# Weight splits at a chunk turn ahead of the expert tiles, first activation splits at later steps, expert rows added during the product

### What does this kernel compute?

```python
x = x + xattn(layernorm(x), ctx)                 # x 8x224x2048, ctx 8x750x2048
def xattn(q, k):  e = softmax(q @ k.T); return e @ k
h = layernorm(x)
base = h @ base_w.T + base_b                     # 2048 -> 2048
hidden, logits = h @ A.T, h @ router_w.T         # R = 64, E = 16
topw, topi = top_k(softmax(logits), 2); topw /= sum(topw) + 1e-6
combine = sum(one_hot(topi, 16) * topw, over the two)
delta = einsum('bse,bsr,eor->bso', combine, hidden, B)
x = x + base + delta * 0.5
```

### What does the change do?

Three edits, beside moving four transposes of the last activations one step later. The first activation tile is split behind value blocks 12, 13, 14 and 16 instead of 9 to 12. In the last visit of a chunk, the first pair of weights of the next one is split ahead of the expert tiles, and the next four pairs behind the product rows of the last expert tile, ahead of the split of the next expert matrix. In g >= 28 the two expert rows are added to the residual while TensorE still multiplies (`add_rows`), and `finish` adds the accumulator last; the load of the next expert rows then waits for those additions (`y_step`).

```diff
--- before.py
+++ after.py
@@ -51,7 +51,7 @@
 LN1_AT = (9, 10)
 QT_AT = (13, 14, 16, 17)
 FIRST_W_AT = (15, 17, 19, 21, 22)
-FIRST_A_AT = (9, 10, 11, 12)
+FIRST_A_AT = (12, 13, 14, 16)
 
 
 def build_identity(pool, ident, sem):
@@ -445,7 +445,7 @@
         def rows_of(t):
             return P if t < FULL else REST
 
-        X2T_TAIL_AT = (2, 5, 8, 11)
+        X2T_TAIL_AT = (3, 6, 9, 12)
         HID_TAIL_AT, HN_TAIL_AT = 1, 6
         HR_AT, ROUTE_AT, COUNT_AT, PLACE_AT, SCATTER_AT = 3, 4, 6, 6, (6, 7, 8, 9)
         Y_FIRST_AT = 11
@@ -625,7 +625,7 @@
                     y_all_stored(sp)
                     sp.wait_ge(tile_done, PAIRED)
                 else:
-                    sp.wait_ge(out_ready, g - 1)
+                    sp.wait_ge(y_step, 2 * n - 2)
                 for i in range(2):
                     rows = slice(i * T + t * P, i * T + (t + 1) * P)
                     sp.dma_start(y_add[:, n % 2, i, :], y_d[rows, c * BANK:(c + 1) * BANK]).then_inc(
@@ -1178,18 +1178,24 @@
                     expert_high(0)
                     expert_high(1)
                     slots_high(0)
+                turn = i == TT - 1 and c < EARLY
+                if turn:
+                    weight_high((c + 1) * PAIRS)
                 for s in Y_TILES.get(g, []):
                     if s % SG == 2 and s // SG + 1 < GROUPS:
                         slots_high(s // SG + 1)
                     rows_out(s)
+                    if turn and s == Y_TILES[g][-1]:
+                        for j in range(1, 5):
+                            weight_high((c + 1) * PAIRS + j)
                     if s + 2 < SL:
                         expert_high(s + 2)
                     if s == Y_TILES[g][0]:
                         store_tile(g - 1)
                 if 1 < g < PAIRED and g not in ROUTING:
                     tile_high(g + 1, (2, 3))
-                if i == TT - 1 and c < EARLY:
-                    for j in range(5):
+                if turn and g not in Y_TILES:
+                    for j in range(1, 5):
                         weight_high((c + 1) * PAIRS + j)
             store_tile(GT - 1)
 
@@ -1466,26 +1472,32 @@
 
             def finish(g):
 
-                n = g - EARLY * TT
                 if chunk_of(g) == EARLY - 1:
                     dve.wait_ge(bias_loaded, (EARLY - 1) * 16 + 16)
                     at_least(dve, out_stored[g % RR], g // RR * 16)
                     addend = bias_b[:, (EARLY - 1) % 2, :]
                 else:
                     dve.wait_ge(res_ready, res_no(g))
+                    if g >= PAIRED:
+                        dve.wait_ge(y_step, 2 * (g - PAIRED) + 2)
                     addend = res[:, g % RR, :]
                 dve.wait_ge(tile_done, g + 1)
                 first = dve.tensor_tensor(res[:, g % RR, :], acc[g % ACCS], addend, ALU.add)
                 first.then_inc(acc_read, 1)
                 dve.wait_ge(acc_read, g + 1)
-                if n < 0:
-                    dve.nop().then_inc(out_ready, 1)
-                    return
-                dve.wait_ge(y_loaded[n % 2], (n // 2 + 1) * 32)
-                dve.tensor_tensor(res[:, g % RR, :], res[:, g % RR, :], y_add[:, n % 2, 0, :], ALU.add).then_inc(y_step, 1)
-                dve.wait_ge(y_step, n + 1)
-                dve.tensor_tensor(res[:, g % RR, :], res[:, g % RR, :], y_add[:, n % 2, 1, :], ALU.add).then_inc(
-                    out_ready, 1)
+                dve.nop().then_inc(out_ready, 1)
+
+            def add_rows(g):
+
+                n = g - EARLY * TT
+                dve.wait_ge(res_ready, res_no(g))
+                for i in range(2):
+                    if i == 0:
+                        dve.wait_ge(y_loaded[n % 2], (n // 2 + 1) * 32)
+                    else:
+                        dve.wait_ge(y_step, 2 * n + 1)
+                    dve.tensor_tensor(res[:, g % RR, :], res[:, g % RR, :], y_add[:, n % 2, i, :],
+                                      ALU.add).then_inc(y_step, 1)
 
             def finish_late(n):
 
@@ -1598,18 +1610,26 @@
                     expert_low(0)
                     expert_low(1)
                     slots_low(0)
+                turn = i == TT - 1 and c < EARLY
+                if turn:
+                    weight_low((c + 1) * PAIRS)
                 for s in Y_TILES.get(g, []):
                     if s % SG == 2 and s // SG + 1 < GROUPS:
                         slots_low(s // SG + 1)
                     rows_out(s)
+                    if turn and s == Y_TILES[g][-1]:
+                        for j in range(1, 5):
+                            weight_low((c + 1) * PAIRS + j)
                     if s + 2 < SL:
                         expert_low(s + 2)
                 if 1 < g < PAIRED and g not in ROUTING:
                     tile_low(g + 1, (2, 3))
+                if g >= PAIRED:
+                    add_rows(g)
                 for n in LATE_TILES.get(g, []):
                     finish_late(n)
-                if i == TT - 1 and c < EARLY:
-                    for j in range(5):
+                if turn and g not in Y_TILES:
+                    for j in range(1, 5):
                         weight_low((c + 1) * PAIRS + j)
             finish(GT - 1)
```

### What did one profiled run look like?

The page is one execution under the profiler, slowest core; times in us unless marked ns, Lnnn a source line. Parts: engine busy times, 40 slices in busy tenths (PEclk is TensorE's granted clock), DMA queues, the critical chain, the costliest instruction groups (busy, mean ns, idle before and its releaser), DMA issues.

```text
span 1384.6 us, 17941 instructions
## 1 busy us (share of the span) xinstructions
PE 1347.0 (97%) x6777; PEld 1103.0 (80%) x6777; DVE 941.5 (68%) x1193; ACT 625.5 (45%) x777; POOL 306.6 (22%) x233
## 2 busy tenths in 40 slices
PE   5999999999999999998999999999999999999998
PEld 4778788887878888886888877887878888888886
DVE  6587778788777778868466467777776564555554
ACT  3355555645565555545421366767775211111010
POOL 2002002020201102020614733444442111111110
PEclk9999999999999999999999999999999999999999
DMA  8968778788877868779656698999984977888784
GB/s 294 296 219 265 218 256 247 229 258 258 281 225 248 265 218 257 237 241 220 209 173 178 188 278 258 313 328 297 327 252 153 342 249 249 275 247 274 245 260 148
DMA packets 160248, 345.34 MB, mean 249 GB/s; under 512 B 51680, under 2 KB 68064, under 8 KB 145760
## 3 DMA queue, kind: packets, MB, share of 16 engines
q1 hardware_dynamic: 141600, 277.06, 64.6%
q0 software_dynamic: 10528, 52.85, 12.0%
q10 hardware_dynamic: 8064, 14.68, 2.9%
HBM read 260.87 MB, written 99.41 MB: 260 GB/s over the span
## 4 chain that ended last, share of the span: by engine, by line
PE 42%; DMA 7%; DVE 3%; issue 1%; ACT 1%; POOL 0%; SPq 0%; POOLq 0%; DVEq 0%
PE scores L887 13%; PE scores L889 13%; PE scores L888 13%; DMA y_scratch<-y_out,yrow_i 5%; PE work L923 2%; PE work L924 2%; DMA a_in<-xT_scratch 1%; DVE a_l L1464 1%; DVE raw_l L1217 1%; DMA res<-x_scratch 0%; DVE w_l L1455 0%; DVE x L1252 0%; DMA hs_scratch<-hg,pos_i 0%; POOL hs_scratch L1680 0%; ACT y_out L1115 0%
## 5 line engine op out<-in xcount | busy, mean ns | idle before, releaser
L887 PE MATMUL scores<-w_h,a_h 128*128 128x512 f32 x896 | 352.6, 393 | 4.0 <-issue 3.2
L889 PE MATMUL scores<-w_h,a_l 128*128 128x512 f32 x896 | 351.8, 393 | 0.0
L888 PE MATMUL scores<-w_l,a_h 128*128 128x512 f32 x896 | 351.3, 392 | 0.0
L1091 ACT ACTIVATE a_h<-a_in 128x512 fp32r<-128x512 f32 x148 | 83.5, 622 | 319.4 <-DMA a_in<-xT_scratch 210.6
L887 PEld LDWEIGHTS scores<-w_h,a_h 128*128 128x128 f32 x896 | 168.9, 188 | 41.8 <-issue 3.6
L889 PEld LDWEIGHTS scores<-w_h,a_l 128*128 128x128 f32 x896 | 168.7, 188 | 38.0
L888 PEld LDWEIGHTS scores<-w_l,a_h 128*128 128x128 f32 x896 | 168.8, 188 | 37.1
L1217 DVE TENSOR_TENSOR raw_l<-raw_in,val_h 128x512 fp32r<-128x512 f32 x192 | 155.4, 827 | 47.1 <-ACT val_h L1017 46.4
L753 PE MATMUL scores<-ctxT_h,nT_h 128*112 128x494 f32 (+1 forms) x512 | 174.0, 340 | 1.1 <-DVE nT_l L1203 1.1
L755 PE MATMUL scores<-ctxT_h,nT_l 128*112 128x494 f32 (+1 forms) x512 | 171.5, 335 | 0.0
L754 PE MATMUL scores<-ctxT_l,nT_h 128*112 128x494 f32 (+1 forms) x512 | 171.4, 335 | 0.0
(11 more groups left out here) (151 smaller groups left out, 1983.6 us busy)
## 6 DMA issues: line engine op xcount, KB each, us to landing
ctxT_in<-in_ctxT_dram SPq DMA_DIRECT2D x64, 750.0 KB, 7.7
raw_in<-in_ctx_dram SPq DMA_DIRECT2D x32, 1280.0 KB
a_in<-xT_scratch SPq DMA_DIRECT2D x37, 1024.0 KB, 7.5
w_in<-in_wT_dram SPq DMA_DIRECT2D x32, 512.0 KB, 8.6
x<-in_x_dram SPq DMA_DIRECT2D x8, 1792.0 KB, 9.5
y_add<-y_scratch SPq DMA_DIRECT2D x56, 256.0 KB, 5.8
late_y<-y_scratch SPq DMA_DIRECT2D x56, 256.0 KB, 6.5
xn<-in_x_dram SPq DMA_DIRECT2D x7, 1792.0 KB, 15.4
```

Source lines behind the costliest of these rows:

```text
L887: pe.matmul(o, ah, wh, start=(k == 0), stop=False)
L888: pe.matmul(o, ah, wl, start=False, stop=False)
L889: last = pe.matmul(o, al, wh, start=False, stop=(k == KD - 1))
```

### How long did it take before?

| | |
|---|---|
| three runs, median | 1385.78 us (1384.99 to 1386.0) |
| profiled execution | 1386.35 us, span 1384.6 us |
| TensorE (PE) busy | 1347.0 us, 97% |
| VectorE (DVE) busy | 941.5 us, 68% |
| ScalarE (ACT) busy | 625.5 us, 45% |
| GpSimd (POOL) busy | 306.6 us, 22% |
| DMA | 345.34 MB, mean 249 GB/s |

### What was expected?

TensorE was taken to bound the kernel, busy 1347.0 of 1384.6 us. Terms 2.0 + 1.5 + 1.4 + 0.3 = 5.2 us took 1385.8 to 1380.6, stated as 1381.0 for possible waits in the expert stage; range 1378.2 to 1384.0.

### Faster or slower?

The kernel needs nearly the same time, 0.37% less.

| | median | range | runs |
|---|---|---|---|
| before | 1387.24 us | 1382.84 to 1391.06 | 19 |
| after | 1382.54 us | 1377.51 to 1389.48 | 19 |

Ratio of after to before 0.9963, 95% interval [0.9949, 0.9976]: 5.1 us faster (0.0037 x 1387.24), and between 3.3 and 7.1 us by the interval. The plain medians differ by 4.7 us. Single runs of one kernel lie up to 12 us apart, so that one trace says little through its whole span; its stretches say more.

A forecast was written before the change was run, and what follows sets the result against it.

The forecast's parts named there:

- the first activation splits: Last batch, value blocks: splits moved behind the 1.88 us TensorE gap where ScalarE waits for the xT load; gain 2.0 us.
- The turn from chunk 0 to chunk 1: Early weight conversion removes 4.7 us at chunk 1's start; a stop for the last weight pair leaves 1.5 us.
- The end: Between last product and last store: two additions of expert rows now run during the product; gain 1.4 us in full.
- The transposes: Tail of attention: later transposes may win back a gap of under 1 us; counted at 0.3 us.
- the forecast's rival: Expert stage: full queues and a 3 us gap cancel the gain, about 1386.3 us; chance of within 0.2%: 0.17.

### Why the kernel is faster, and what of the prediction held

The kernel takes 0.9963 of the time before, interval [0.9949, 0.9976], about 5.1 us less. The forecast was 1381.0 us from 1385.8, 4.8 us less. The size fits, but in part by luck: two terms of the sum were off in opposite directions, one of them for a reason that the forecast did not see.

**Main cause: the first activation splits.** With them (and four transposes) moved alone the kernel ran at 0.9968 [0.9953, 0.9982] of the time before. ScalarE stood for the load of that tile with the value conversions behind it in its program, and TensorE ran out of values. Two traces with the old place show how one follows from the other: a wait of 3.23 us on ScalarE and a gap of 1.88 us on TensorE in the kernel before; 4.69 and 3.34 us with only the turn edit in. Both grow by 1.46 us. The stretch from the last batch's first value product to the linear layer took 38.53 and 40.39 us in those two, and 35.80 to 35.82 us in all four traces with the splits moved, 2.7 to 4.6 us less; the transposes come behind this stretch and have no part in it. When only the load was issued ahead of four weight loads, the splits staying where they were, it took 35.27 us: it was the late load and not a crowded VectorE. The Trainium skill, TensorE: Matmul & The Clock Gate, Part 1, states that the queues of ScalarE and VectorE are strictly first in, first out; the trace agrees, with values waiting 3.23 us behind a split that waited for a transfer.

The forecast had this mechanism, and counted 2.0 us, less than the whole loss of the stretch, since the splits would now run into those of the weights. That was the term mis-sized: it measured 2.7 us against the very trace it was read from and 4.6 us against the other. The splits of the weights took back only about 0.3 us (gaps of 0.69 and 0.68 us at later blocks, against 0.43 and 0.68 before). And the load's landing varies from run to run, from 12.4 to 14.0 us behind the first value product in the six traces in which this load was issued behind the four weight loads, so one trace gives one sample of the gap. In the trace with the longer gap the granted clock also fell to half (1.2 GHz) for 3.4 us after it, which in the other it did not. The new place is not free of the load either: the split's turn comes 13.4 us behind the first value product, and where the load landed at 14.0 us (in the kernel with the late weight pairs moved too) ScalarE still waited 0.5 us, without a gap on TensorE.

**The turn from chunk 0 to chunk 1: here a step failed.** The forecast said that early splits remove 4.7 us, that TensorE would then stop about 2.5 us at step 14 for the last weight pair, and kept 1.5 us. (Step 14 began at 848.19 in the trace before, not at about 847.7, so that its own working gives a stop of about 2.0 us.) The first part held: chunk 1 starts at 829.08 us with no gap. The rest did not. TensorE stopped earlier, before the visit's second expert tile, for 5.23 us, since ScalarE's program has the split of that last pair ahead of the product rows which must leave first; the pair's split began at 843.32 us, when its load had landed, and at 843.20 in the kernel before. The half clock then lasted 6.8 us, of which 1.3 us still lay in the gap, instead of 3.4 (in another trace it lasted 6.8 us at the old gap too, so that this part is not the edit's alone). Put in alone, the turn edit ran at 1.0002 [0.9986, 1.0018] of the time before; taken out of the changed kernel, it left 0.9966 [0.9951, 0.9982] against 0.9963. So no gain of it can be seen; whole runs cannot exclude the 1.5 us that were counted, and what failed for certain is the place and the length of the stop. With the two late splits moved behind those rows the gap was gone: three gaps of 0.47, 1.69 and 1.13 us took its place, and visits 12 to 14 took 50.77 us instead of 54.72. The last of them is the stop at step 14 which the forecast named: it is real, but shows only once the rows no longer wait behind that split. It is 1.13 us long, after 1.69 us that TensorE had lost two steps earlier.

What the turn edit loses in visits 12 to 14 (55.0 and 54.7 us against 51.7 to 53.1 in four traces without it) comes back in visits 15 to 27 (214.3 and 214.7 against 215.8 to 220.2). Shorter waits for the expert rows do not explain all of it: TensorE waited 1.6 and 2.2 us for them there with the edit, and 2.0, 2.3, 3.0 and 4.3 us without. In three of the four traces without the edit the clock also fell to half once for 3.4 us in these visits, and in the two with it never. Whether the edit is the cause stays open: two traces against four, with a spread of 4.4 us among the four, do not settle it.

**The end: right.** Forecast 1.4 us. From the end of the last product to the end of the span it took 5.28 us in every trace with the old order and 3.91 or 3.92 us in every trace with the additions during the product: 1.36 us, without scatter, and too little to be seen in whole runs. From visit 28 to the last product it took 309.54 us in all seven traces, so the additions cost nothing where they run now.

**The transposes: not confirmed.** Counted at 0.3 us. The gap before them was 0.8 us before. With the edit it was nearly nothing (0.1 us) in the changed kernel and in the one with the turn edit taken out, and 1.0 and 1.4 us in two others. In the kernel before,

```profile
670.55 2.20 ACT L1091 ACTIVATE a_h<-a_in 128x512 fp32r<-128x512 f32 x4 [5.23 <-DMA a_in<-xT_scratch]
```

ScalarE begins to split the third activation tile when its load lands, and the transposes start 4.31 us later, at 674.86. The two traces in which the gap stayed have the same 4.31 us. So the gap hangs on the landing of that load, which the edit leaves as it is.

Together: 2.7 to 4.6 us (first activations) + 1.4 (end) + 0 (turn) = 4.1 to 6.0 us, which holds the measured 5.1. In the forecast's rival the expert stage would take the whole gain back, by waits for weights and for the stores of expert rows. No gain of the turn edit was left, but through the order in ScalarE's program; the gain before that stage and the one behind it were not touched.

### What carries over to other kernels?

A wait that stands first in an engine's program holds back all behind it, whatever it feeds: put a split that needs a transfer behind the work that TensorE will want sooner, or issue the transfer earlier, and check not only the gap that is removed but the next item of the same queue that now comes too early. A gap that a transfer sets should be priced from several traces, since it varies: the same gap was 1.88 us in one trace and 3.34 in another. Work taken out from between the last product and the last store was the surest gain here: 1.36 us in every trace.

### What did the runs show of the hardware?

One 1 MB load, issued 2.2 us earlier and ahead of four loads of 0.5 MB on the same queue, landed in 11.7 us instead of 16.0; the four loads, now behind it, took 13.7 us (median) instead of 11.4. The Trainium skill, DMA: Bandwidth & Descriptors, Queues, rings and completion order, states that descriptors are consumed in ring order on each engine; the earlier landing agrees with that.

Gaps on TensorE had different sequels, and their length alone does not tell which. Among those near 2 us in the last batch and the linear layer the granted clock stayed full after 1.88, 2.17 and 2.28 us, and fell to 0.5 for 3.4 us after 1.97, 2.00, 2.02 and 2.27 us. After 3.34 us it fell for 3.4 us, after the 3.2 us at the turn for 3.4 us in three traces and for 6.8 us in the fourth, the kernel with the activation splits alone. Around the gaps of 5.23 and 5.37 us it was 6.8 us. Where it was 6.8 us, the fall began 0.7 to 1.3 us before the gap ended. The same stretch with a gap of 2.28 us in the kernel before and of 2.27 us in the changed kernel with the turn edit taken out:

```profile
943.00:951.00 8.00, 5.70 (x24) 4.05 (x23) 6.91 (x10) 6.29 (x8) 2.74 (x3) 1.00 0.70 230
943.00:951.00 8.00, 5.72 (x20) 3.89 (x20) 7.37 (x10) 5.71 (x9) 2.89 (x2) 0.87 0.90 262
```

At 0.5, the 1.2 GHz level, matmuls of 512 columns stood 0.43 us apart instead of 0.23. In these lines the granted clock is the column behind the busy times. Windows of the changed kernel around its long gap and around 1016 us:

```profile
829.00:855.00 26.00, 20.77 (x83) 16.54 (x82) 17.66 (x16) 14.82 (x16) 5.39 (x5) 0.87 0.73 235
1012.00:1024.00 12.00, 11.59 (x52) 9.19 (x51) 9.54 (x11) 9.44 (x12) 6.90 (x4) 1.00 0.81 254
```

and the same of the kernel before:

```profile
829.00:850.00 21.00, 17.84 (x73) 14.01 (x72) 15.22 (x12) 13.70 (x18) 3.21 (x3) 0.92 0.69 232
1012.00:1024.00 12.00, 10.00 (x38) 7.76 (x37) 9.72 (x11) 7.72 (x11) 6.24 (x4) 0.86 0.93 285
```

Around 1016 us the kernel after lost less (1.00 against 0.86, a gap of 0.41 us against 2.00), though no edit touches these instructions. Over the seven traces the gap there ran from none to 2.17 us, with either order at the turn, so this looks like part of the scatter among runs.
